# Local attention in blocks of 64 queries and 128 keys, with the state-space blocks merged

## What was changed

The local attention computes scores of 64 queries by 128 keys, with operands of 64 rows and 64 columns, two query blocks side by side; a unit has 512 score columns in place of 768. The mask for the first tile is a second table. The probabilities are transposed in one part per head. The first 64 queries of a tile use a copy of the values shifted by 64 tokens, `v_late`, which nine DMAs fill at the start of each layer's attention; the last 64 use `v` as it is. In the state-space part "ssb" is merged into "ssa", with the gates in two runs of 8 tiles and the small operations set between the convolution's; the state's multiplication by its decay goes from one VectorE instruction to four of ScalarE per chunk; the mean square in "ssd" comes from VectorE's bn_stats in place of ScalarE's Square, and six banks hold the products in place of two.

```diff
-                    for ct in range(4):
-                        if ct == 2:
...
+                    project(0)
+                    project(1)
+                    gates(range(0, 8))
+                    project(2)
+                    gates(range(8, T))
+                    project(3)
+                    pe.wait_ge(d_v, 3)
+                    flat = decay[:].rearrange("p t h -> p (t h)")
+                    for k, mask in enumerate((upto, after, ones)):
+                        ins = nc.tensor.matmul(turned[:, 0, k * HT:(k + 1) * HT], mask[:], flat, start=True, stop=True)
+                    ins.then_inc(sums_done, 1)
...
-                        if ct:
-                            silu(ct - 1)
...
+                    raws(0)
+                    raws(1)
+                    gates(range(0, 8))
+                    raws(2)
+                    gates(range(8, T))
+                    raws(3)
+                    silu(0)
+                    silu(1)
+                    silu(2)
+                    nc.scalar.activation(a_exp[:], a_log, ACT.Exp).then_inc(d_a, 1)
+                    act.wait_ge(d_v, 1)
+                    nc.scalar.activation(e[:], size[:], ACT.Exp, scale=-1.0).then_inc(d_a, 1)
+                    act.wait_ge(d_v, 2)
+                    nc.scalar.activation(lu[:], u[:], ACT.Ln).then_inc(d_a, 1)
+                    act.wait_ge(sums_done, 1)
+                    nc.scalar.activation(grow[:], turned[:, 0, 0:3 * HT].rearrange("p (k n) -> p k n", k=3), ACT.Exp)\
+                        .then_inc(grown, 1)
                     silu(3)
...
-                    for ct in range(4):
+                    def conv(ct, middle=None):
...
+                    conv(0)
+                    conv(1)
+                    conv(2, {3: sizes})
+                    conv(3, {2: tails, 3: decays})
+                    for k in range(2):
+                        nc.vector.tensor_scalar(w_out[:, k], w_out[:, k], norm_w[:, k:k + 1], None, ALU.mult)
                     dve.wait_ge(grown, 1)
                     nc.vector.tensor_tensor(dt_after[:], dt[:], grow[:, 1].rearrange("p (t h) -> p t h", h=HEADS_S),
                                             ALU.mult)
-                    for k in range(2):
-                        nc.vector.tensor_scalar(w_out[:, k], w_out[:, k], norm_w[:, k:k + 1], None, ALU.mult)
...
-                @block.tensor
-                def _(pe):
-                    pe.wait_ge(d_v, 3)
...
+                    def scale_state(c):
+                        act.wait_ge(m["state_ready"], c + 1)
+                        if c >= 1:
+                            act.wait_ge(m["y_done"], c)
+                        for h in range(HEADS_S):
+                            part = slice(h * HEAD_S, (h + 1) * HEAD_S)
+                            nc.scalar.activation(state[:, (c + 1) % 2, part], state[:, c % 2, part], ACT.Copy,
+                                                 scale=grow_all[:, c, h:h + 1]).then_inc(m["state_scaled"], 1)
+
                     for c in range(T):
                         act.wait_ge(m["front"], c + 1)
                         if c >= 2:
@@ -410,6 +436,8 @@
                         if c >= 2:
                             act.wait_ge(m["mix_ready"], c - 1)
                         nc.scalar.activation(fade[:, c % 2], between[:, c % 2], ACT.Exp).then_inc(m["fade_ready"], 1)
+                        if c >= 1:
+                            scale_state(c - 1)
...
-                        dve.wait_ge(m["state_ready"], c + 1)
-                        nxt = state[:, (c + 1) % 2]
+                        if c + 1 < T:
+                            nxt = state[:, (c + 1) % 2]
+                            dve.wait_ge(m["state_scaled"], HEADS_S * (c + 1))
+                            dve.wait_ge(m["st_done"], c + 1)
+                            nc.vector.tensor_tensor(nxt, nxt, st_ps[:, 0:INNER], ALU.add)\
+                                .then_inc(m["state_ready"], 1)
                         if c >= 1:
-                            dve.wait_ge(m["y_done"], c)
-                        link(nc.vector.tensor_tensor(nxt.rearrange(h4, h=HEADS_S),
-                                                     state[:, c % 2].rearrange(h4, h=HEADS_S),
-                                                     per_head(grow_all[:, c]), ALU.mult))
-                        dve.wait_ge(m["st_done"], c + 1)
-                        nc.vector.tensor_tensor(nxt, nxt, st_ps[:, 0:INNER], ALU.add).then_inc(m["state_ready"], 1)
+                            dve.wait_ge(m["gated"], c)
...
+                        if t >= PROD:
+                            pe.wait_ge(m["out_ready"], t - PROD + 1)
...
-                        if t:
-                            act.wait_ge(m["sq"], t)
-                        nc.scalar.activation(square[:], gate[:, t], ACT.Square, accum_out=total[:, t:t + 1])\
-                            .then_inc(m["sq"], 1)
-                    act.wait_ge(m["sq"], T)
-                    act.wait_ge(m["eps_ready"], 1)
-                    nc.scalar.activation(rms[:], total[:], ACT.Sqrt, bias=eps[:, 0:1], scale=1.0 / INNER)\
-                        .then_inc(m["total_ready"], 1)
-                    for t in range(T):
+                        if t == PROD:
+                            act.wait_ge(m["eps_ready"], 1)
+                            act.wait_ge(m["mean_sq"], 1)
+                            nc.scalar.activation(rms[:], total[:], ACT.Sqrt, bias=eps[:, 0:1])\
+                                .then_inc(m["total_ready"], 1)
...
+                    for t in range(T):
+                        nc.vector.bn_stats(stats[:, t], gate[:, t]).then_inc(m["order"], 1)
+                    for t in range(T):
+                        dve.wait_ge(m["order"], t + 1)
+                        ins = nc.vector.bn_aggr(moments[:, t], stats[:, t])
+                    link = Chain(dve, m["order"])
+                    link.n = T
+                    link(ins)
+                    link(nc.vector.tensor_tensor(total[:], moments[:, :, 0], moments[:, :, 0], ALU.mult))
+                    nc.vector.tensor_tensor(total[:], total[:], moments[:, :, 1], ALU.add).then_inc(m["mean_sq"], 1)
...
-KEYS = WINDOW + P
+KEYS = 2 * WINDOW
...
-        probs = s.sb("probs", [P, SLOTS, HH, W])
-        before = s.sb("before", [P, 2, HH * P])
-        own = s.sb("own", [P, 2, HH * P])
+        probs = s.sb("probs", [P, SLOTS, HH, KEYS])
+        across = s.sb("across", [P, 2, HH * P])
+        v_late = s.sb("v_late", [P, T, INNER_L])
...
-        own_ps = s.ps("own_ps", [P, CH])
-        before_ps = s.ps("before_ps", [P, CH])
+        turned = s.ps("turned", [P, 2, CH])
         oT_ps = s.ps("oT_ps", [P, CH])
         prod = s.ps("prod", [P, CH])
...
+        late = ((0, 1), (1, 4), (4, 8), (8, 12), (12, T))
+        v_moved = [s.sem(f"v_moved{k}") for k in range(len(late))]
+
 
         with nc.Block() as block:
+
+            @block.sync
+            def _(sync):
+                for k, (lo, hi) in enumerate(late):
+                    if lo:
+                        sync.dma_start(v_late[0:64, lo:hi], v[64:P, lo - 1:hi - 1]).then_inc(v_moved[k], 16)
+                    sync.dma_start(v_late[64:P, lo:hi], v[0:64, lo:hi]).then_inc(v_moved[k], 16)
...
                 def front(u):
                     t, half = divmod(u, 2)
-                    lo = first_key(u)
                     if u >= 2:
                         pe.wait_ge(m["exp_done"], u - 1)
                     for b in range(2):
-                        nc.tensor.matmul(sim[:, u % 2, b, 0:2 * KEYS], const["ident16"][:], band[:], start=True,
+                        nc.tensor.matmul(sim[:, u % 2, b, 0:2 * KEYS], const["ident16"][:],
+                                         band[:, int(t == 0) * 2 * KEYS:(int(t == 0) + 1) * 2 * KEYS], start=True,
                                          stop=False)
                     for k in range(2):
                         pair = 2 * half + k
-                        for b in range(2):
-                            bank = sim[:, u % 2, b]
-                            rows = slice(b * 64, b * 64 + 64)
-                            ins = nc.tensor.matmul(bank[:, k * KEYS + lo:(k + 1) * KEYS],
-                                                   qkT[rows, pair, t * P:(t + 1) * P],
-                                                   qkT[rows, PAIRS + pair, t * P - WINDOW + lo:(t + 1) * P],
-                                                   start=False, stop=(k == 1))
+                        for q in range(2):
+                            lo = WINDOW if t == 0 and q == 0 else 0
+                            at = t * P + q * WINDOW
+                            for b in range(2):
+                                rows = slice(b * 64, b * 64 + 64)
+                                ins = nc.tensor.matmul(sim[q * 64:q * 64 + 64, u % 2, b, k * KEYS + lo:(k + 1) * KEYS],
+                                                       qkT[rows, pair, at:at + WINDOW],
```

(134 more changed lines are left out.)

9 lines of the change are left out of this document (2 added, 7 removed).

## The program it belongs to

```python
xBC = silu(conv4(xBC) + conv_b)
dt  = softplus(zxbcdt[..., D_INNER + CONV_DIM:] + dt_bias)
h   = h * exp(dt * A) + dt * x * B          # scan over tokens
y   = (h @ C + D * x) * silu(z)
y   = y * rsqrt(mean(y * y) + EPS) * norm_w
out = layernorm(y @ out_proj_w + x)

# local attention: 8 heads of 64, windows of 64 tokens
# each window of 64 queries sees its own 64 keys and the 64 of the window before
mask = (i < j) | (i > j + WINDOW) | (j == -1)
attn = softmax(where(mask, -max, q @ k.T))   # per window: 64 x 128
out  = attn @ v                              # 64 x 128 by 128 x 64
```

## The kernel as it stood

| | |
|---|---|
| time, median of 3 | 2432.08 us (2427.37 to 2432.56) |
| the profiled execution | 2424.45 us, span 2422.6 us |
| TensorE (PE) busy | 2123.5 us, 88% of the span, 11662 instructions |
| VectorE (DVE) busy | 1629.8 us, 67% |
| ScalarE (ACT) busy | 1383.3 us, 57% |
| GpSimd (POOL) busy | 900.5 us, 37% |

### Its profile

One profiled execution on the slowest core, in us unless ns is written; L12 is line 12 of the kernel. 1 busy time (PEld: TensorE's weight loads), 2 busy tenths in 40 slices (PEclk: granted clock), 3 DMA queues, 4 the chain that ended last, 5 costly groups with the idle time before them and its releaser, 6 DMA issues. The chain is left out here.

```text
span 2422.6 us, 38119 instructions
## 1 busy us (share of the span) xinstructions
PE 2123.5 (88%) x11662; PEld 1305.8 (54%) x11662; DVE 1629.8 (67%) x3035; ACT 1383.3 (57%) x2804; POOL 900.5 (37%) x889
## 2 busy tenths in 40 slices
PE   4745898889964799999999999999999999996497
PEld 2533486547742455555555555555555555553254
DVE  5767765576655677777677776777776777773544
ACT  4333665366520477777677776777776777773121
POOL 0635632474302334444344343443434434442000
PEclk8887899989986799999999999999999999998598
DMA  1001000000004476767677676677766776673100
GB/s 32 1 1 58 1 2 27 5 1 2 2 12 153 132 235 231 242 230 240 207 232 241 231 239 232 218 232 238 231 231 219 239 232 233 228 242 123 36 1 18
DMA packets 224395, 345.62 MB, mean 143 GB/s; under 512 B 16992, under 2 KB 169696, under 8 KB 223904
## 3 DMA queue, kind: packets, MB, share of 16 engines
q1 hardware_dynamic: 224160, 342.86, 42.9%
HBM read 148.55 MB, written 136.31 MB: 118 GB/s over the span
## 5 line engine op out<-in xcount | busy, mean ns | idle before, releaser
L1503 DVE TENSOR_REDUCE g.most<-g_score 128x1 f32<-128x512 f32 x1028 | 639.5, 684 | 350.5 <-PE g_score L1473 347.9
L1511 ACT ACTIVATE g.probs<-g_score,g.bias 128x1024 f32<-128x1024 f32 x514 | 568.6, 1111 | 67.1 <-DVE g.bias L1506 55.7
L1473 PE MATMUL g_score<-g.keys,g.q_unit 128*128 128x512 f32 x2056 | 561.2, 413 | 25.4 <-DMA g.q_unit<-g.q_pair 11.8
L1496 ACT ACTIVATE g.near<-g_turned 128x512 f32<-128x512 f32 x512 | 305.4, 597 | 322.1 <-PE g_turned L1492 322.1
L1473 PEld LDWEIGHTS g_score<-g.keys,g.q_unit 128*128 128x128 f32 x2056 | 360.7, 190 | 145.0 <-ACT g.probs L1511 61.8
L1492 PEld LDWEIGHTS g_turned<-top.ident,g.probs 128*128 128x128 f32 x2048 | 234.1, 140 | 243.0 <-issue 208.1
L1570 DVE STREAM_TRANSPOSE g.blocks<-g.probs 128x1024 f32<-128x1024 f32 x256 | 318.9, 1246 | 23.9 <-DMA bounce<-g.blocks 16.2
L1492 PE MATMUL g_turned<-top.ident,g.probs 128*128 128x128 f32 x2048 | 321.6, 279 | 0.0
L1524 PE MATMUL g_mix_ps<-g.near,mid.y_tok 128*64 128x512 f32 x1056 | 258.7, 611 | 6.6 <-DMA g.far<-bounce 6.6
L1524 PE MATMUL g_mix_ps<-g.far,mid.y_tok 128*64 128x512 f32 x1056 | 255.2, 605 | 0.0
L1590 POOL TENSOR_TENSOR mid.y_tok<-mid.y_tok,g.waves 128x512 f32<-128x512 f32 x128 | 164.3, 1284 | 231.9 <-ACT mid.y_tok L1488 231.9
(11 more groups left out here) (362 smaller groups left out, 3184.9 us busy)
## 6 DMA issues: line engine op xcount, KB each, us to landing
bounce<-g.blocks SPq DMA_DIRECT2D x256, 512.0 KB, 5.2
g.far<-bounce SPq DMA_DIRECT2D x256, 512.0 KB, 4.4
g.q_unit<-g.q_pair SPq DMA_DIRECT2D x132, 256.0 KB, 4.7
g.keys<-g.k_part SPq DMA_DIRECT2D x256, 64.0 KB, 3.5
g.far<-g.near SPq DMA_DIRECT2D x8, 512.0 KB, 5.8
lt.turns<-turns SPq DMA_DIRECT2D x1, 2048.0 KB, 9.1
g.waves<-g_waves SPq DMA_DIRECT2D x1, 2048.0 KB, 10.2
g.keys<-g.probs SPq DMA_DIRECT2D x16, 128.0 KB, 2.3
```

The costliest lines, as they stand in the source:

```text
L1473: ins = nc.tensor.matmul(score[:, b], q[:, part], k_of(b), start=(part == 0), stop=(part == 1))
L1496: nc.scalar.activation(near[:, w, tiles, r * P:(r + 1) * P], turned[:].rearrange("p (t n) -> p t n", n=P), ACT.Copy).then_inc(m["near_copi ...
L1503: nc.vector.tensor_reduce(most[:, slot, k:k + 1], score[:, k], AX.X, ALU.max, negate=True)\
L1511: nc.scalar.activation(probs[:, slot, k * 2 * CH:(k + 1) * 2 * CH], score[:, 2 * k:2 * k + 2].rearrange("p b n -> p (b n)"), ACT.Exp, bias ...
```

## Timing with the edit

New time over old: 0.9557, so faster.

| | before | after |
|---|---|---|
| time, median of four executions (lowest to highest) | 2432.32 us (2427.37 to 2433.67) | 2322.77 us (2319.93 to 2327.47) |
| profiled execution, span | 2422.6 us | 2318.1 us |
| PE, DVE busy | 2123.5, 1629.8 us | 2038.6, 1579.4 us |
| ACT, POOL busy | 1383.3, 900.5 us | 1374.9, 867.1 us |
| mean granted clock | 0.935 | 0.940 |

The ratio is 0.9557, 95% interval 0.9539 to 0.9574: the kernel is 110 us faster, against 71 us forecast. The two profiled executions lie 104.5 us apart, and it is these 104.5 us that the traces divide.

The account below looks back on a forecast made before the run. The prediction took TensorE to bound the local attention and VectorE the state-space part. From 2432 us it took 45 for the attention and 26 for the state-space part, giving 2361 us, range 2335 to 2388 us.

Parts of the forecast that it names:

- TensorE bound the attention: Local attention: TensorE busy 10.00 of 10 us at full clock; VectorE, ScalarE and GpSimd at 7.18, 5.47 and 3.17.
- the transposes halve: Local attention: transposes per unit fall from 0.93 us to about 0.48.
- The step that failed: Local attention: time not in proportion to columns; mask and scores 1.27 to 1.1 us, values 1.07 to 0.8 per unit.
- The forecast's sum: Local attention: 2.4 us per unit in place of 3.27, 0.85 less, 54 us over 64 units.
- The cut to 45 us: Local attention: of 54 us only 45 kept, because ScalarE needs more and the engines will meet more often.
- The estimate of 2.35 us per unit for ScalarE: Local attention: ScalarE, with four shorter exponentials and a copy, needs 2.35 us per unit.
- State-space part, 26 us forecast: State-space part, VectorE the limit: interleaving 12 us, scan 8, mean square 6, together 26 us.
- 12 forecast: State-space gates: VectorE idle 3.6 of 10 us and a separate block follows; interleaving gives 12 us.
- not 8: Scan: 0.80 us per chunk off VectorE would give 12.8 us; with GpSimd and TensorE near behind, 8.
- 6 were forecast for the mean square: State-space part: the mean square on VectorE beside ScalarE's copies gives 6 us.
- GpSimd's total load: Scan: GpSimd busy 8.18 of 10 us, near behind VectorE's 9.62, one reason to expect 8 us, not 12.8.
- The way to the other side: Local attention: quarter-array instructions don't overlap, about 0.11 us each; unit about 4.9 us, kernel near 2480 us; slower 0.04.

## Looking back

### Why the prediction fell short

The main cause of the measured outcome is that TensorE, which alone sets the steady pace of the local attention, does 1.25 us less work per unit (2.02 in place of 3.27 us; a unit is one tile of 128 queries with 4 of the 8 heads, 64 of them in the two layers). Over 64 units that is 80 us, and the kernel with the new attention alone, its state-space part as before, was 80 us faster (2346.95 beside 2427.12 us). The merged and relieved state-space part added 24 us.

Point by point:

- The forecast had TensorE bound the attention. So it does, before and after. With the four transposes of a unit done twice, 0.44 us more of TensorE's work, each steady unit took that much longer and the kernel 28.9 us more.
- It had the transposes halve, from 0.93 us to an estimated 0.48. They took 0.49.
- The step that failed: the prediction did not expect time in proportion to columns, because the number of instructions stays or doubles, and put mask and scores at 1.1 us and values at 0.8. They took 0.91 and 0.62. The two terms together were 0.37 us per unit too high, 24 us of the kernel.
- For the values the columns are what fell. Their 16 records went from 128 to 64 columns each and from 1.07 to 0.62 us. With two matmuls in a row on each half of the array's columns, the order of the kernel before, they took 0.67 us, so 0.40 us come with the columns and some 0.05 from alternating the halves. With four in a row on one half they took 0.89 us per unit, and the kernel 18 us more.
- For the scores columns alone don't explain it. The records doubled from 8 to 16 while each went from 192 to 128 columns, so that the columns of a unit rose from 1536 to 2048, and still the scores alone fell from 0.85 to 0.60 us, from 106 to 37.5 ns a record. Eight records of the output projection, which use the whole array with 128 columns, took 1.00 us, 125 ns each. So quarter-array records must overlap about three deep (an estimate from these two figures); the prediction counted on overlap, but on too little of it. At half the columns (64), with the scores against the 64 earlier keys left out, the same 16 records took 0.39 us, so columns and not only instructions were being paid for down to this size. An order that puts two matmuls in a row on one quarter changed 0.60 us to 0.62 and the time not at all. How the quarters share the records is therefore open: the runs show their pace, not its mechanism.
- The forecast's sum: its terms (0.48, 1.1 and 0.8) make 2.38 us, 0.89 less than 3.27, which is 57 us over 64 units and not 54. The cut to 45 us, for engines that would meet more often, was the second error. No engine but TensorE took part in the steady limit, as the doubled transposes show. These 12 us and the 24 us of the two terms make up the 35 us by which the attention's gain was missed. The estimate of 2.35 us per unit for ScalarE was also high: in the kernel after it is busy 8.51 of 10 us at 2.49 us per unit, about 2.1 us. With half the score columns it was busy 37.46 of 40 us, and the steady units still followed TensorE.
- State-space part, 26 us forecast: 25.3 by the traces. Its terms were less right than its sum, and that the sum came out so near is luck. The merged blocks brought the scan's start forward by 13.7 us (12 forecast). The scan itself became 2.8 us shorter, not 8. From the scan's last chunk to the second norm 8.7 us were gained (45.9 us before, 37.2 after), where 6 were forecast for the mean square. VectorE was also not the limit everywhere, as the forecast had it: while the gates were made (30 to 40 us of the kernel before) TensorE was busy 9.49 of 10 us and VectorE 6.38. With the blocks interleaved VectorE is busy 9.89, 9.86 and 9.62 of 10 us in the three stretches from 20 to 50 us.
- The scan's small gain: the state's multiplication, 0.83 us, left VectorE, but the addition of `x_sk` that VectorE does later in the same chunk went from 0.47 to 1.17 us, since it now starts 0.15 us after a product of GpSimd that takes 1.03 us. The multiplication had itself ended 0.28 us after another product of GpSimd, so that some 0.4 of its 0.83 us was a wait. The prediction feared GpSimd's total load; what came was its place in time. This is read from the two traces; no run isolates it. The Trainium skill, "SBUF — State Buffer", section "SBUF: two separate sides", says that a VectorE instruction with two SBUF inputs and a GpSimd instruction that reads SBUF lock a shared pair of ports for the whole instruction; by that rule the addition should wait for GpSimd's product to end, and the trace agrees: the product ends at 100.85 us and the addition at 101.14.
- The latent attention was to stay as it was: the rest of the program took 1711.9 us before and 1713.7 after.
- The way to the other side, quarter-array records at some 0.11 us each, did not come near: the score records took 37.5 ns and the value records 38.

### What to carry to other kernels

When TensorE has no gap in a stage and its neighbours stand at 5 to 7 of 10 us, count what is taken off TensorE in full; the forecast cut its own sum to 45 us out of caution, and 80 came. When matmuls use half the array, alternate the halves from one instruction to the next: four in a row on one half cost 18 us here, and two in a row about 5. A neighbour that is busy 8.5 or even 9.4 of 10 us isn't a limit by that share: look whether the steady units still shorten by what was taken off. Before moving work off VectorE, look at what GpSimd does at the moment when VectorE's next instruction with two SBUF inputs will start, and how much of the instruction's own time is a wait for GpSimd: of 0.83 us moved here, some 0.4 was.

### What the runs showed of the hardware

- Value matmuls of 128 rows, 64 columns of weights and 64 moving columns in float32, at a granted clock of 1.00: 16 records took 0.61 us with halves alternating, 0.67 in pairs and 0.89 in fours, or 38, 42 and 56 ns each.
- Score matmuls on quarters (64 rows, 64 columns of weights): 16 records with their weight loads took 0.60 us at 128 columns and 0.39 at 64, hence 37.5 and 24.4 ns each; whole-array records of 128 columns in the output projection took 125. The Trainium skill, "TensorE: Matmul & The Clock Gate", section "Wait — 56ns, not 53.3ns?", gives a floor of about 25 ns from start to start for small matmuls; the 24.4 ns at 64 columns lie at about that figure.
- One VectorE addition of 256 float32 columns from SBUF took 0.47 or 1.17 us, by how long a GpSimd product ran beside it. Both times it ended 0.28 to 0.29 us after that product, and so did a multiplication that took 0.83 us.
